# First expert's rows without the round trip: batches 0 to 2 loaded early, the last batch laid on by one-hot products

### Which function is being tuned?

```python
x = x + tanh(g_xattn[0]) * xattn(layernorm(x), ctx, w_qkv, w_proj, b_proj)      # x: (4, 512, 256)
xf = layernorm(x).reshape(2048, 256)
scores = softmax(xf @ router_w, axis=-1)
expert_weights, top_experts = top_k(scores, 2)
for k in range(2):
    # capacity 256: the rows of each expert's first 256 tokens
    xe = where(valid, xf[tok_idx], 0.0)
    h  = gelu(einsum('ech,ehf->ecf', xe, w1), approximate=True)                # w1: (8, 256, 1024)
    ye = einsum('ecf,efh->ech', h, w2)                                         # w2: (8, 1024, 256)
    out = out + zeros.at[tok_safe].add(ye) * expert_weights[:, k][:, None]
x = x + tanh(g_ffn[0]) * (out.reshape(4, 512, 256) + bias)
```

### What was edited?

The slots of the first expert are loaded once before the last batch's scatter, with the rows of batches 0 to 2 in them, and TensorE turns them into two banks, as products with the identity that leave the sum open. The last batch's normalised rows are cut into a high and a low part (ScalarE, GpSimd). VectorE compares the slot number of each token with a row of numbers 0 to 511, which gives one-hot rows (`lays`), and TensorE adds the last batch's rows to the same banks by products with them. The high part of the turned rows is made by ScalarE instead of VectorE. The scatter is kept; the first expert's slots are loaded again behind it, for the weights and token numbers. The low part of the first expert's w2 is made by VectorE within the hidden products and no longer ahead of the router's result. Some tiles change their place in SBUF.

```diff
+            sp.wait_ge(v_set, NGROUP)
+            for k in range(TOPK):
+                sp.wait_ge(scattered[k], (B - 1) * (QT * 16))
+            sp.dma_start(xe[0][:, :, :], slot_dram[0:SLOTS, :].rearrange("(s p) c -> p s c", p=P)).then_inc(first_in, 16)
             sp.wait_ge(pv_done, NGROUP * KT)
-
-            for k, done in enumerate((first_in, xe_in[0])):
+            sp.wait_ge(first_ready, 1)
+            for k in range(TOPK):
                 sp.wait_ge(scattered[k], B * QT * 16)
-                sp.dma_start(xe[0][:, 2 * k:2 * k + 2, :],
-                             slot_dram[k * CAP:(k + 1) * CAP, :].rearrange("(s p) c -> p s c", p=P)).then_inc(done, 16)
+            load_rows(0, 0)
             load_rows(1, 1)
...
+                        if what == "router" and n == B - 1:
+                            pool.wait_ge(xd_cut, 1)
+                            pool.tensor_tensor(xd_p[1][:, :, :], xd[:, :, 0:C], xd_p[0][:, :, :], ALU.subtract) \
+                                .then_inc(xd_cut, 1)
...
                             act.activation(x1T[:, 0, :], bank(4), ACT.Copy).then_inc(x1T_done, 1)
+                            act.activation(xd_p[0][:, :, :], xd[:, :, 0:C], ACT.Copy).then_inc(xd_cut, 1)
...
+            for c in range(2):
+                act.wait_ge(first_ready, c + 2)
+                act.activation(xeT[0][:, c, :], bank(c), ACT.Copy).then_inc(first_hi, 1)
             hidden(0)
...
                             dve.wait_ge(last_ready, 4)
                             dve.tensor_copy(x1T[:, 1, :], bank(5)).then_inc(x1T_done, 1)
-
-                            cut_w2(0, 0, 0)
-                            cut_w2(0, 0, 1)
...
                             link(dve.tensor_tensor(base[:, :, :], base[:, :, :], slot_f[:, :, :], ALU.add))
+                            if n == B - 1:
+                                dve.wait_ge(slot_no_done, 1)
+                                lay(0)
                             dve.tensor_tensor(slot_u[:, :, :], base[:, :, :], over[:, :, :], ALU.add) \
                                 .then_inc(slot_done, 1)
+                            if n == B - 1:
+                                for t in range(1, QT):
+                                    lay(t)
...
+            def lay(t):
+                for k in range(TOPK):
+                    at = slice(k * CAP, (k + 1) * CAP)
+                    ins = dve.tensor_scalar(lays[:, t, at], slot_no[:, at], base[:, t, k:k + 1], None, ALU.is_equal)
+                ins.then_inc(laid, 1)
...
-            cut_rows(0, 0, halves=True)
-            hidden(0, 0, first=True)
+            for c in range(2):
+                dve.wait_ge(first_hi, c + 1)
+                dve.tensor_tensor(xeT[1][:, c, :], bank(c), xeT[0][:, c, :], ALU.subtract).then_inc(first_lo, 1)
+            dve.sem_inc(xeT_done, 2)
+            hidden(0, 0)
+            dve.wait_ge(xe_in[0], 16)
+            tokens(0, 0)
...
                             if n == B - 1:
-                                keep_busy(12, bank(6))
+                                first_early()
...
+            def first_early():
+
+                pe.wait_ge(first_in, 16)
+                for s in range(SLOTS // P):
+                    for c in range(2):
+                        mm = pe.matmul(bank(c)[:, s * P:(s + 1) * P], xe[0][:, s, c * P:(c + 1) * P], ident[:, :],
+                                       start=(s == 0), stop=False, skip_group_check=True)
+                mm.then_inc(first_ready, 1)
+                keep_busy(4, bank(6))
...
             def first_rows():
 
-                for h, came in enumerate((first_in, xe_in[0])):
-                    keep_busy((44, 12)[h], bank(6))
-                    pe.wait_ge(came, 16)
-                    for c in range(2):
-                        for s in range(2):
-                            mm = pe.transpose(bank(2 * h + c)[:, s * P:(s + 1) * P],
-                                              xe[0][:, 2 * h + s, c * P:(c + 1) * P], ident[:, :])
-                        mm.then_inc(first_ready, 1)
+                keep_busy(6, bank(6))
+                pe.wait_ge(xd_cut, 2)
+                for c in range(2):
+                    for t in range(QT):
+                        if c == 0:
+                            pe.wait_ge(laid, t + 1)
+                        for part in xd_p:
+                            mm = pe.matmul(bank(c), part[:, t, c * P:(c + 1) * P], lays[:, t, :], start=False,
+                                           stop=(t == QT - 1 and part is xd_p[1]), skip_group_check=True)
+                    mm.then_inc(first_ready, 1)
                 pe.sem_inc(xeT_ready, 2)
...
+            FIRST_PASSES = [(0, 0), (1, 0), (0, 1)]
...
-                        if f == 0 and (a, b) == PASSES[0]:
-                            if first:
-                                pe.wait_ge(first_done, 3 + c)
-                            else:
-                                pe.wait_ge(xeT_done, n * 2 + (c + 1))
+                        if f == 0 and first:
+                            pe.wait_ge((first_hi, first_lo)[b], c + 1)
+                        elif f == 0 and (a, b) == PASSES[0]:
+                            pe.wait_ge(xeT_done, n * 2 + (c + 1))
```

More of the change, by code:

```diff
@@ L218, in build @@
         w_r = sb("w_r", [P, 2, EW], F32, phase1)
-        xd = sb("xd", [P, QT, ROW], F32, phase1)
         with ExitStack() as early:
@@ L242, in build @@
         slot_f = sb("slot_f", [P, QT, TOPK], F32, phase1)
-        slot_u = sb("slot_u", [P, QT, TOPK], U32, phase1)
         shift0 = sb("shift0", [P, B * QT], F32, phase1)
@@ L253, in build @@
             ctx_lo0 = sb("ctx_lo0", [P, 2, T], F32R, early)
-        pexp = [sb(f"pexp{i}", [P, HG, T], F32, phase1) for i in range(NP)]
+        pexp = [sb(f"pexp{i}", [P, HG, T], F32, phase1) for i in range(2)]
+        xd = sb("xd", [P, QT, ROW], F32, phase1)
+        slot_u = sb("slot_u", [P, QT, TOPK], U32, phase1)
+        pexp += [sb(f"pexp{i}", [P, HG, T], F32, phase1) for i in range(2, NP)]
         phase1.close()
@@ L266, in build @@
         xeT = [sb(f"xeT_{h}", [P, 2, SLOTS], F32R, phase2) for h in ("hi", "lo")]
+        with ExitStack() as early:
+            slot_no = sb("slot_no", [P, SLOTS], F32, early)
+            xd_p = [sb(f"xd_{h}", [P, QT, C], F32R, early) for h in ("hi", "lo")]
+            lays = sb("lays", [P, QT, SLOTS], F32R, early)
         w1_p.append([sb(f"w1_{h}1", [P, 2, F], F32R, phase2) for h in ("hi", "lo")])
@@ L310, in build @@
         scattered = [sem("first_choices_scattered"), sem("second_choices_scattered")]
-        first_in, first_ready, first_done = sem("first_half_in"), sem("first_ready"), sem("first_done")
+        first_in, first_ready, first_hi, first_lo = (sem(n) for n in (
+            "first_rows_in", "first_ready", "first_hi", "first_lo"))
+        slot_no_done, xd_cut, laid = sem("slot_no_done"), sem("xd_cut"), sem("laid")
         w_raw_in = [sem(f"w_raw_in{i}") for i in range(2)]
@@ L674, in steps @@
                         if what == "norm1" and c >= STEPS:
+                            pool.iota(slot_no[:, :], pattern=[[1, SLOTS]], base=0, channel_multiplier=0,
+                                      allow_small_or_imprecise_dtypes=True).then_inc(slot_no_done, 1)
                             cut_w1(0, 0)
+                        if what == "router" and n == B - 1:
+                            pool.wait_ge(xd_cut, 1)
+                            pool.tensor_tensor(xd_p[1][:, :, :], xd[:, :, 0:C], xd_p[0][:, :, :], ALU.subtract) \
+                                .then_inc(xd_cut, 1)
                         if what in ("proj0", "proj1"):
@@ L733, in steps @@
                             else:
+                                pool.wait_ge(first_in, 16)
                                 hold(0)
@@ L1206, in _, with cut_rows, tokens @@
             steps(0, STEPS + PERIOD)
-            def cut_rows(n, k, halves=False):
-                if halves:
-                    for h in range(2):
-                        for c in range(2):
[L1214 to L1219, removed]
-                else:
[L1221 to L1225, removed]
+            def cut_rows(n, k):
+                for c in range(2):
+                    dve.wait_ge(xeT_ready, n * 2 + (c + 1))
+                    link(dve.tensor_copy(xeT[0][:, c, :], bank(c)))
+                    dve.tensor_tensor(xeT[1][:, c, :], bank(c), xeT[0][:, c, :], ALU.subtract) \
+                        .then_inc(xeT_done, 1)
+                tokens(n, k)
+            def tokens(n, k):
                 dve.wait_ge(rows_added, n + 1)
@@ L1235, in results, with hidden @@
                                       ALU.mult).then_inc(y_done, 1)
-            def hidden(n, k, first=False):
+            def hidden(n, k):
                 for f in range(FT):
@@ L1242, in hidden @@
                         .then_inc(hid_done, 1)
-                    if f in (1, 3) and not first:
+                    if f in (1, 3):
```

(15 more changed lines are left out.)

### What does the profiler show before the change?

One profiled execution on the slowest core, in us unless ns is written; L12 is line 12 of the kernel. 1 busy time (PEld: TensorE's weight loads), 2 busy tenths in 40 slices (PEclk: granted clock), 3 DMA queues, 4 the chain that ended last, 5 costly groups with the idle time before them and its releaser, 6 DMA issues.

```text
span 690.9 us, 13301 instructions
## 1 busy us (share of the span) xinstructions
PE 656.9 (95%) x5068; PEld 390.6 (57%) x5068; DVE 464.2 (67%) x700; ACT 441.9 (64%) x790; POOL 274.4 (40%) x361
## 2 busy tenths in 40 slices
PE   8989999999999999999999999997799999999993
PEld 6535334333435333443334444367698899889983
DVE  7888865989668999689997883034346445644540
ACT  2424866888667888777887787852257545754550
POOL 6162513160245360270711444322354475456533
PEclk9999999999999999999999999999999999999997
DMA  7699537487156464175533001130715454636012
GB/s 258 212 176 263 164 49 213 71 190 135 36 66 183 61 143 70 26 169 70 119 77 38 2 2 38 56 122 16 231 17 172 91 141 130 174 66 166 11 19 30
DMA packets 48765, 73.85 MB, mean 107 GB/s; under 512 B 6796, under 2 KB 31989, under 8 KB 48712
## 3 DMA queue, kind: packets, MB, share of 16 engines
q1 hardware_dynamic: 41992, 63.52, 37.8%
q0 software_dynamic: 6720, 9.61, 7.0%
HBM read 46.33 MB, written 27.36 MB: 107 GB/s over the span
## 4 chain that ended last, share of the span: by engine, by line
PE 72%; DVE 12%; POOL 7%; issue 3%; ACT 2%; DMA 2%; SPq 0%; POOLq 0%; DVEq 0%
PE ps L1419 18%; PE ps L1439 15%; PE ps L1588 13%; PE ps L1600 12%; DVE mx L1042 6%; PE ps L1327 3%; PE ps L1333 2%; PE ps L1278 2%; PE ps L1482 2%; POOL xd L717 1%; POOL xd L651 1%; ACT pexp L879 1%; PE ps L1449 1%; DVE stats L981 1%; PE ps L1473 1%
## 5 line engine op out<-in xcount | busy, mean ns | idle before, releaser
L1042 DVE TENSOR_REDUCE mx<-ps 128x1 f32<-128x1024 f32 x256 | 310.3, 1223 | 60.3 <-PE ps L1278 59.0
L879 ACT ACTIVATE pexp<-ps 128x512 f32<-128x512 f32 x512 | 278.0, 598 | 48.9 <-PE ps L1419 40.6
L1419 PE MATMUL ps<-q,k 50*128 50x512 f32 x512 | 190.8, 447 | 0.0
L1278 PE MATMUL ps<-k,q 48*128 48x512 f32 x512 | 185.0, 445 | 4.0 <-DVE mx L1042 3.5
L1439 PE MATMUL ps<-pexp,v_ones 128*32 128x256 f32 x2048 | 163.4, 391 | 4.7 <-ACT o_t L885 2.3
L1419 PEld LDWEIGHTS ps<-q,k 50*128 50x128 f32 x512 | 78.1, 184 | 94.6 <-ACT pexp L879 53.9
L1439 PEld LDWEIGHTS ps<-pexp,v_ones 128*32 128x32 f32 x2048 | 40.8, 108 | 95.6 <-issue 74.6
L945 ACT ACTIVATE hid<-ps 128x512 f32<-128x512 f32 x64 | 38.4, 600 | 87.7 <-PE ps L1588 81.2
L1278 PEld LDWEIGHTS ps<-k,q 48*128 48x128 f32 x512 | 76.2, 184 | 16.3 <-DVE mx L1042 12.0
L1600 PE MATMUL ps<-w_hi,hid_hi 128*128 128x256 f32 x256 | 72.6, 284 | 0.0
L1241 DVE TENSOR_TENSOR hid_lo<-hid,hid_hi 128x512 fp32r<-128x512 f32 x64 | 44.2, 691 | 41.7 <-ACT hid_hi L947 41.7
(11 more groups left out here) (159 smaller groups left out, 835.1 us busy)
## 6 DMA issues: line engine op xcount, KB each, us to landing
w_raw<-w SPq DMA_DIRECT2D x16, 1024.0 KB, 7.4
k<-k_parts SPq DMA_DIRECT2D x90, 128.0 KB, 4.8
q<-q_parts SPq DMA_DIRECT2D x90, 64.0 KB, 4.6
slot_rows<-empty SPq DMA_DIRECT2D x16, 259.0 KB, 5.0
xe<-slot_rows SPq DMA_DIRECT2D x7, 518.0 KB, 4.4
ctxk<-ctx_kT SPq DMA_DIRECT2D x4, 512.0 KB, 6.4
v_stash<-ctx_v SPq DMA_DIRECT2D x4, 512.0 KB, 7.7
k_parts<-ctx_hi SPq DMA_DIRECT2D x4, 512.0 KB, 3.6
```

The source lines that it names most:

```text
L879: act.activation(buf[:, 2 * pair + j, :], scores_bank(st.n), ACT.Exp).then_inc(exp_done, 1)
L1042: dve.reduce_max(mx[:, u // SLOTS_PER_GROUP % 2, at:at + 1], bank(2 * (u % 2), 2).rearrange("p a t -> p (a t)"), AX_X).then_inc(max_done, 1)
L1278: mm = pe.matmul(bank(2 * (u % 2) + at), q6[rows, col, qt * P:(qt + 1) * P], k6[rows, col, at * 512:(at + 1) * 512], start=True, stop=True)
L1419: pe.matmul(scores_bank(st.n), k6[rows, col, kt * P:(kt + 1) * P], q6[rows, col, :], start=True, stop=True).then_inc(st_ready, 1)
```

### What were the times without the change?

| | before |
|---|---|
| median of 3 runs | 694.44 us |
| profiled execution | 692.7 us |
| its span | 690.9 us |
| TensorE busy | 656.9 us (95%) |
| VectorE busy | 464.2 us (67%) |
| ScalarE busy | 441.9 us (64%) |
| GpSimd busy | 274.4 us (40%) |
| mean granted TensorE clock | 0.994 of full |

### What was predicted before the run?

After attention the kernel was taken as one chain, with TensorE nearly gapless from the first hidden product; 694.4 - 11.5 (earlier start) + 1 (second expert's rows) = 683.9 us, range 682.3 to 687.0.

### What happened to the run time?

Run time went down by 1.2%.

The kernel takes 686.44 us (median of 4 runs, 685.19 to 686.95) against 694.42 us (4 runs, 693.99 to 694.55): 8.0 us less, ratio 0.9884 with a 95% interval of 0.9866 to 0.9901, so it is faster by 1.2%, clear of the noise. The profiled execution took 685.19 us, the quickest of the four; its span is 683.5 us against 690.9.

A forecast was written before the change was run, and what follows sets the result against it.

The forecast's parts named there:

- That an earlier start comes through to the end: After attention, TensorE runs through eight experts almost without a gap, so an earlier first hidden product should reach the kernel's end.
- The new path up to the first product: From slots to first hidden block: scatter, load, transposes and cuts, 16.5 us, replaced by comparisons and products; 11.5 us won.
- the eight comparisons: VectorE's 256-wide slot-number comparisons: 0.37 us each, first two from about 476.3 us, last done at about 479.4.
- The sixteen one-hot products: TensorE's products adding the last batch's rows: first half ends at 479.9 us, second at 481.8.
- The first hidden block: First expert's first block of hidden products: would end near 483.5 us instead of 495.0.
- taking the low part of w2 out of VectorE's way: Ahead of the slots, 2.35 us of VectorE leaves; the logits' transpose ends at 471.59, so about 0.6 us is won.
- VectorE's two cuts for the low part of w2: Within the first expert's hidden products: the low w2 cuts are covered by them, as for the other experts.
- 1 us given back: Second expert's rows, wanted at about 493.6 us instead of 505 while the scatter lands no earlier: 1 us charged.
- the 4.3 us of a load: Second expert's load, issued at 489.3 us behind the first expert's, now twice as large: takes 4.3 us or more.
- a falling clock: Slower case: TensorE's clock falls during the new waits so that all 11.5 us go back; chance of slower 0.03.
- The slower case's 697 us: Whole kernel, if rows or weights held TensorE until after 505 us or its clock fell: 697 us; chance 0.03.

### Why was the prediction right in its direction and 2.5 us too low?

**The main cause of the outcome.** The kernel is faster because TensorE no longer stands behind the last batch's scatter and the load of the first expert's slots. The first hidden product (of the first expert's rows with w1) starts at 481.55 us instead of 493.59. With all of the change in place, but that product made to wait for the reloaded slots again, the kernel took 694.35 us against 694.03 us for the old one (ratio 0.9995, 0.9967 to 1.0023): the gain hangs on this one wait. The rest of the change (the low part of w2 made later, the cuts made by ScalarE, the places in SBUF) brings nothing that could be measured there. Small gains are not excluded: the interval allows some 2 us either way, and that kernel's first hidden product came 5.05 us behind the scatter's landing instead of 4.27, as it waited for all 512 slots in one load.

**That an earlier start comes through to the end: right.** The lead was 7.52 us at the second expert's hidden products and 7.55 us at the last product; seven experts passed it on whole.

**The new path up to the first product: right in size, 11.5 us forecast, 11.62 measured** at the end of the first expert's hidden products. Part of the agreement is luck: the comparisons of slot numbers began 0.5 us later than forecast (476.82 us), and they were about as much quicker. I had put the eight comparisons at 0.37 us each; they took 0.62 + 1.66 = 2.28 us, 0.29 each. The sixteen one-hot products were forecast to end at 481.8 us; the last began at 481.33. The first hidden block was forecast to end at 483.5 and did near 483.4. That taking the low part of w2 out of VectorE's way wins 0.6 us at the router's softmax was right: from VectorE's copy of the turned rows (x1T) to the softmax's first step it took 2.18 us before and 1.53 after, 0.65 won. But two comparisons now stand ahead of the slot numbers, and in this execution the whole stretch began 0.54 us later, so the slots were no earlier.

**That VectorE's two cuts for the low part of w2 are covered by the hidden products: right for TensorE; for the scatter it is open.** TensorE waited for neither of them. But the first of them, at 486.97 to 488.19 us, together with a cut of the hidden rows behind it, ran while GpSimd issued the scatter's last piece, and that instruction took 1.58 us instead of 0.97. So it did in all five traces with this overlap (1.57 to 1.63), against 0.97 or 0.98 in the three without it, of the old kernel and of those made to wait for the slots. The scatter's last rows landed 0.6 us later behind it, on the very path that TensorE came to wait for. That the cut is the cause rests on the coincidence alone: no run moved this cut by itself, and two earlier pieces of the scatter that ran beside a cut of the hidden rows took 0.97 us as ever.

**The step that failed: 1 us given back, where 4.1 us were.** I had named the right place, the second expert's rows, wanted by TensorE 11.6 us earlier while the scatter lands no earlier, and charged 1 us. Measured:

- The wait itself was 2.44 us. The scatter landed 1.05 us later than before (490.37 instead of 489.32; 0.4 from the slots, 0.6 from its last piece), and the rows another 5.45 us later, second in the queue behind a load that was now twice as large. I had taken the 4.3 us of a load in the old kernel almost as it stood. With the two loads exchanged the rows landed 3.70 us behind the scatter, the wait fell to 0.68 us, and the kernel took 681.41 us against 685.38 for the changed kernel beside it.
- What followed the wait, 1.66 us, was no term of the sum at all; about 1.45 us of it is TensorE's clock. TensorE had nothing to do for 2.4 us; its granted clock went to half, for about 3.4 us, and the eight turns and 96 results behind the wait took 13.85 us instead of 12.19. At full clock but behind a wait, in the kernel with the two loads exchanged, they took 12.40, which leaves 1.45 for the clock. The fall came towards the end of the wait in one trace and 1.4 us after it in the other. With the same wait filled by ten unread products, the clock stayed at full, turns and results took 11.97 us (0.43 of that gain is not the clock's and has no shown cause), and the kernel took 682.94 us: 0.9855 of the old kernel beside it, against 0.9878 for the changed kernel without filling, 1.6 us, with intervals that overlap. I had mentioned a falling clock only as what might undo everything, while the old kernel's filling products were being cut from 56 to 6 and no filling stood in the place where the new wait would be. The Trainium skill, "TensorE: Matmul & The Clock Gate", section "What's actually happening", says that the clock gate has two levels and is set by how busy TensorE has been; the traces agree, with 1.00 before the wait, 0.51 behind it, and 1.00 where the wait was filled.

11.5 - 1 = 10.5 us were forecast, 11.62 - 2.44 - 1.66 = 7.52 us came in the two traces (span 7.4 us less), 8.0 us in the medians. The difference between 7.4 and 8.0 is of the size by which executions of one kernel differ here (the old kernel's profiled execution was 1.7 us under its median, the new one's 1.25), and I give it no cause. 686.44 us lies within the range of 682.3 to 687.0 us, but near its upper end: the width of the range took in a cost that the sum did not have. The slower case's 697 us was no sum either; with all 11.5 us gone back and the 1 us charged it would have been 695.4.

### What carries over to other kernels?

When a stage is pulled ahead of a transfer, the next consumer of that same transfer may become the first one to wait. Work out when its data land, from the landing of what precedes it and its place in the queue. Put the load that TensorE waits for first; here two exchanged lines were worth 4.0 us, half of what the change itself had brought. Then ask what TensorE does in the new wait: an idle 2.4 us cost about another 1.5 us of clock, and ten products that nobody reads bought it back.
Size such filling by the time of a whole product and not of a record, since 2.4 us too much of it cost all that the clock had given.

### What did the runs show that I had not expected?

- One product of two 128x128 float32 tiles stands as two records in the trace: 21 products as 42 records in 4.69 us, 100 as 200 in 22.33 us, 0.223 us for a product. A transpose of such a tile stands as one: the eight turns are 8 records in 0.88 us, 0.11 us each.
- An operation of VectorE with two inputs in SBUF was held up by one of GpSimd. The residual's addition by GpSimd and one of the cuts of the hidden rows began together (489.19 and 489.16 us); the cut took 3.01 us instead of 0.69. It was the same in the traces with the exchanged loads and with the ten filling products. VectorE's timeline of the kernel after, from 486.9 us, with the first cut for the low part of w2:

```profile
486.97 1.22 DVE L1232 TENSOR_TENSOR w_lo<-w_raw,w_hi 128x1024 fp32r<-128x1024 f32 x1
488.10 0.68 DVE L1265 TENSOR_TENSOR hid_lo<-hid,hid_hi 128x512 fp32r<-128x512 f32 x1
489.16 3.01 DVE L1265 TENSOR_TENSOR hid_lo<-hid,hid_hi 128x512 fp32r<-128x512 f32 x1 [0.37 <-ACT hid_hi L965]
```

GpSimd's timeline of the same stretch, with the scatter's last piece:

```profile
487.45 1.58 POOL L674 DMA_INDIRECT slot_rows<-xd,slot_u  x1 [0.30 <-issue]
...
489.19 2.42 POOL L760 TENSOR_TENSOR x_sb<-x_sb,bias_row 128x1024 f32<-128x1024 f32 x1
```

3.01 - 0.69 = 2.32 us is nearly the 2.42 us of the GpSimd operation. The Trainium skill, "SBUF — State Buffer", section "SBUF: two separate sides", says that a VectorE operation with two SBUF inputs and a GpSimd operation that reads SBUF exclude each other for the whole instruction; this trace agrees. It cost TensorE nothing here, which waited for the rows.
